# Expert layers in four parts instead of three, x loaded in pieces, and the table cleared inside the power layer

**Trace summary.** The page is one execution under the profiler, slowest core; times in us unless marked ns, Lnnn a source line. Parts: engine busy times, 40 slices in busy tenths (PEclk is TensorE's granted clock), DMA queues, the critical chain, the costliest instruction groups (busy, mean ns, idle before and its releaser), DMA issues. The chain is left out here.

```text
span 3442.7 us, 61108 instructions
## 1 busy us (share of the span) xinstructions
PE 2529.3 (73%) x17102; PEld 2163.2 (63%) x17102; DVE 1999.7 (58%) x7175; ACT 1382.2 (40%) x4097; POOL 886.2 (26%) x884
## 2 busy tenths in 40 slices
PE   1873999356579489999998589944530898958777
PEld 1763989345579477777776489944430674437777
DVE  3676355343635878888887624444458793336623
ACT  0531777211169352222222156635641563223433
POOL 0115764400063400000000476362212231022100
PEclk9985999667579799999999599976765899968899
DMA  5130444200424222333331233321100121000034
GB/s 199 55 105 37 135 127 110 78 14 0 107 90 125 71 96 90 113 109 132 127 115 55 66 114 113 95 79 45 37 18 11 68 97 59 0 15 0 0 120 128
DMA packets 243762, 271.71 MB, mean 79 GB/s; under 512 B 41284, under 2 KB 193860, under 8 KB 243524
## 3 DMA queue, kind: packets, MB, share of 16 engines
q1 hardware_dynamic: 221764, 222.66, 20.5%
q0 software_dynamic: 21760, 46.18, 4.4%
HBM read 183.81 MB, written 81.27 MB: 77 GB/s over the span
## 5 line engine op out<-in xcount | busy, mean ns | idle before, releaser
L654 ACT ACTIVATE top_hidden<-top_ps_up,top_b_up 128x128 f32<-128x128 f32 x960 | 274.8, 369 | 102.8 <-PE top_ps_up L583 97.1
L1522 PE MATMUL _scan_ps_reset_candidate<-x,ident 128*128 128x256 f32 (+1 forms) x822 | 260.8, 402 | 1.8 <-PEq L84 1.8
L583 PE MATMUL top_ps_up<-top_rows_t,top_w_up_here 128*128 128x128 f32 x1920 | 259.1, 279 | 0.8 <-ACT top_rows_t L637 0.7
L591 PE MATMUL top_ps_out<-top_w_down,top_hidden 128*128 x1920 | 253.5, 275 | 1.9 <-DVE top_out L823 1.8
L532 POOL DMA_INDIRECT top_rows_back<-sorted_out,top_slot x192 | 189.1, 985 | 207.7 <-DMA sorted_out<-top_out 125.7
L583 PEld LDWEIGHTS top_ps_up<-top_rows_t,top_w_up_here 128*128 128x128 f32 x1920 | 237.9, 195 | 2.2 <-ACT top_rows_t L637 1.6
L591 PEld LDWEIGHTS top_ps_out<-top_w_down,top_hidden 128*128 128x128 f32 x1920 | 233.6, 192 | 2.6 <-issue 2.6
L510 POOL IOTA top_expert_number_int<- 128x8 int32 x2 | 0.3, 138 | 903.2 <-POOLq L84 903.2
L823 DVE TENSOR_TENSOR top_out<-top_ps_out,top_b_down 128x128 f32<-128x128 f32 x240 | 69.6, 290 | 228.2 <-PE top_ps_out L591 226.1
L583 PE MATMUL glu_ps_up<-glu_rows_t,glu_w_up_here 128*128 128x128 f32 x1408 | 190.8, 279 | 7.3 <-DVE glu_hidden L813 4.6
L583 PEld LDWEIGHTS glu_ps_up<-glu_rows_t,glu_w_up_here 128*128 128x128 f32 x1408 | 173.3, 194 | 10.4 <-ACT glu_rows_t L637 8.6
(11 more groups left out here) (487 smaller groups left out, 6771.3 us busy)
## 6 DMA issues: line engine op xcount, KB each, us to landing
recur_adj_adj<-adj_band_scaled SPq DMA_DIRECT2D x32, 896.0 KB, 4.6
slice_weights<-make_sw SPq DMA_DIRECT2D x32, 512.0 KB, 2.6
spread_sw<-slice_weights SPq DMA_DIRECT2D x32, 512.0 KB, 3.6
recur_scan_push_adj<-in_push_adj SPq DMA_DIRECT2D x62, 256.0 KB
top_rows<-sorted_in SPq DMA_DIRECT2D x120, 128.0 KB
sorted_out<-top_out SPq DMA_DIRECT2D x120, 128.0 KB
recur_adj_adj<-in_far_adj SPq DMA_DIRECT2D x28, 512.0 KB, 4.3
sorted_in<-table_zeros SPq DMA_DIRECT2D x20, 576.0 KB
```

Of the source, the lines that this page charges most:

```text
L583: last = nc.tensor.matmul(ps_u[n % 2][:, c * P:(c + 1) * P], w_here[n % 2][:, c * P:(c + 1) * P], g_t[n % 2][:], start=True, stop=True)
L591: last = nc.tensor.matmul(ps_o[n % 2][:, 0:D], hid[n % 3][:, c * P:(c + 1) * P], wd[:, bass.ds(expert[n] * (HC * D) + c * D, D)], start=c ...
L654: last = nc.scalar.activation(hid[n % 3][:, c * P:(c + 1) * P], ps_u[n % 2][:, c * P:(c + 1) * P], ACT.Relu, bias=bu[:, bass.ds(expert[n] ...
L1522: return nc.tensor.matmul(out, lhs, rhs, start=start, stop=stop, skip_group_check=True)
```

**Old kernel.**

| | glu (E=16, top 2) | second expert layer (E=8, top 1) | third expert layer (E=8, top 2) |
|---|---|---|---|
| tiles of rows | 176 | 88 | 152 |
| scatters | 279.4 to 443.4 | 940.5 to 1021.3 | 1924.1 to 2087.5 |
| last table ready | 329.6 | 976.3 | 1964.4 |
| first row tile transposed | 345.9 | 977.1 | 1989.0 |
| last down product | 631.5 | 1152.6 | 2280.5 |
| gathers | 451.3 to 673.8 | 1047.3 to 1182.8 | 2103.6 to 2322.9 |

**Computes.**

```python
x = x + _L0_gnn_ref(_layernorm(x), adj, ...)   # powers of the adjacency, 4 of them
x = x + _L0_ffn_ref(_layernorm(x), ...)        # 16 experts, top 2, silu(y w1) * (y w2), then w3
x = x + _L1_gnn_ref(_layernorm(x), adj, ...)
x = x + _L1_ffn_ref(_layernorm(x), ...)        # 8 experts, top 1, ReLU, capacity 1.25
x = x + _L2_gnn_ref(_layernorm(x), adj, ...)
x = x + _L2_ffn_ref(_layernorm(x), ...)        # 8 experts, top 2, ReLU
x = x + _L3_gnn_ref(_layernorm(x), adj, ...)
x = x + _L3_ffn_ref(_layernorm(x), ...)
```

**Change tried.** x is loaded by eight DMAs, and VectorE computes each piece's moments when that piece has landed; the statistics stage uses them. The table is cleared by 16 larger stores, one in each turn of the power layer, from a buffer that the load stage sets to zero; the table has 24 * 8 * 128 rows instead of 20 * 9 * 128. The expert layers have four parts of 12, 20, 20 and 12 tiles instead of three of 24, 24 and 16, so 192, 96 and 160 tiles of rows, and the routing of part 3 comes behind that of part 2; ScalarE's and TensorE's order of routing is written for four parts. The loop over the tiles and the rule that places the additions in it are as before.

```diff
--- before.py
+++ after.py
@@ -113,14 +113,26 @@
 
 def load_inputs(nc, core, x):
 
+
+    PIECES = 8
+    EACH = TILES // PIECES
     with Stage(nc, "load") as st:
-        loaded = st.sem("x_loaded")
+        loaded = [st.sem(f"x_loaded{k}") for k in range(PIECES)]
         zeroed = st.sem("identity_zeroed")
         with st.block() as block:
             @block.sync
             def _(sp):
-                sp.dma_start(core.x[:], x.rearrange("b (h p) d -> p (b h) d", p=P)).then_inc(loaded, 16)
-                sp.wait_ge(loaded, 16)
+                for k in range(PIECES):
+                    some = x[k * EACH // HALVES:(k + 1) * EACH // HALVES, :, :]
+                    sp.dma_start(core.x[:, k * EACH:(k + 1) * EACH, :], some.rearrange("b (h p) d -> p (b h) d", p=P)).then_inc(loaded[k], 16)
+
+            @block.vector
+            def _(dve):
+                nc.vector.memset(core.zeros[:], 0.0)
+                for k in range(PIECES):
+                    dve.wait_ge(loaded[k], 16)
+                    for t in range(k * EACH, (k + 1) * EACH):
+                        nc.vector.bn_stats(core.parts[:, t, :], core.x[:, t, :])
 
             @block.gpsimd
             def _(pool):
@@ -169,7 +181,14 @@
                 nc.scalar.activation(root[:], root[:], ACT.Sqrt).then_inc(rooted, 1)
 
 
+TURNS = 4
+UP = 512
+ROWS_MAX = 24 * 8 * P
+CLEARED = B // 2
+
+
 def power_graph_block(nc, core, adj_t, w_t, conv_w, conv_b):
+
 
     POWERS = 4
     SLOPE = 0.2
@@ -192,7 +211,8 @@
         rinv_ready, acc_ready, x_added = [st.sem(n, CREDIT) for n in ("rinv_ready", "sum_ready", "x_added")]
         cur_added = [st.sem(f"powers_added{s}", CREDIT) for s in range(2)]
         own = st.sem("vector_steps")
-        passed = st.sem("pool_passed")
+        passed, cleared = st.sem("pool_passed"), st.sem("rows_cleared")
+        rows = core.sorted_in.rearrange("n d -> (n d)").rearrange("(a p f) -> a p f", a=CLEARED, p=P)
         with st.block() as block:
             @block.sync
             def _(sp):
@@ -204,6 +224,8 @@
 
                         sp.wait_ge(prod[POWERS - 1], freed(i * 2 + s))
                         sp.dma_start(a_t[s][:], adj_t[i * 2 + s, :, :].rearrange("(h p) n -> p h n", p=P)).then_inc(adj_loaded[s], 16)
+                    sp.dma_start(rows[i, :, :], core.zeros[:]).then_inc(cleared, 16)
+                sp.wait_ge(cleared, 16 * CLEARED)
 
             def loop(eng, turn):
 
@@ -327,39 +349,7 @@
                 loop(dve, turn)
 
 
-TURNS = 4
-UP = 512
-ROWS_MAX = 20 * 9 * P
-
-
-def start_tables(nc, core, st):
-
-    PART = 9 * P
-    zeros = st.sb("zeros", [P, PART])
-    zeroed, written = st.sem("zeros_ready"), st.sem("table_written")
-    pieces = ROWS_MAX * D // (P * PART)
-    flat = core.sorted_in.rearrange("(a p r) d -> a p (r d)", a=pieces, p=P)
-    with st.block() as block:
-        @block.vector
-        def _(dve):
-            nc.vector.memset(zeros[:], 0.0).then_inc(zeroed, 1)
-
-        @block.sync
-        def _(sp):
-            sp.wait_ge(zeroed, 1)
-            for a in range(pieces):
-                sp.dma_start(flat[a, :, :], zeros[:]).then_inc(written, 16)
-    return written, 16 * pieces
-
-
-def finish_tables(nc, st, written, count):
-    with st.block() as block:
-        @block.sync
-        def _(sp):
-            sp.wait_ge(written, count)
-
-
-PARTS = (24, 24, 16)
+PARTS = (12, 20, 20, 12)
 STARTS = tuple(sum(PARTS[:p]) for p in range(len(PARTS)))
 LARGEST = max(PARTS)
 ROUTED = 4
@@ -595,11 +585,12 @@
                 pe.wait_ge(gate_loaded, 32)
                 route(0, None)
                 pe.wait_ge(upto_ready, 1)
-                route(1, 3)
+                route(1, 1)
                 route(2, 2)
-                count(2)
+                route(3, 2)
+                count(3)
                 pe.wait_ge(weights, 16 * weight_loads)
-                pe.wait_ge(table_ready, 3)
+                pe.wait_ge(table_ready, len(PARTS))
                 expert = experts_at(pe, 0)
                 transpose_rows(0)
                 transpose_rows(1)
@@ -659,20 +650,28 @@
                     act.wait_ge(variance, k + 1)
                     nc.scalar.activation(root[:, a:b], root[:, a:b], ACT.Sqrt).then_inc(rooted, 1)
 
+                def keep(a, b):
+                    for n in range(a, b):
+                        keep_y_t(n)
+
+                first, second, third = FIRST_GROUP[1:]
                 root_of(0, 0, STARTS[1])
-                for n in range(4):
-                    keep_y_t(n)
+                keep(0, first - 1)
                 root_of(1, STARTS[1], STARTS[2])
-                for n in range(4, FIRST_GROUP[2]):
-                    keep_y_t(n)
+                keep(first - 1, first + 1)
                 exp_of(0)
-                root_of(2, STARTS[2], TILES)
-                for n in range(FIRST_GROUP[2], GROUPS_ROUTED):
-                    keep_y_t(n)
+                keep(first + 1, second - 1)
+                root_of(2, STARTS[2], STARTS[3])
+                keep(second - 1, second + 2)
                 exp_of(1)
+                keep(second + 2, third - 1)
+                root_of(3, STARTS[3], TILES)
+                keep(third - 1, third + 2)
                 exp_of(2)
+                keep(third + 2, GROUPS_ROUTED)
+                exp_of(3)
                 act.wait_ge(weights, 16 * weight_loads)
-                act.wait_ge(table_ready, 3)
+                act.wait_ge(table_ready, len(PARTS))
                 expert = experts_at(act, 0)
                 if act_copies:
                     copy_w(0)
@@ -689,7 +688,7 @@
                             copy_w(n + 2)
                     if n + 1 < QT:
                         gate(n + 1)
-                root_of(3, 0, TILES)
+                root_of(len(PARTS), 0, TILES)
 
             @block.vector
             def _(dve):
@@ -895,8 +894,12 @@
                 normalise(2)
                 choose(1)
                 assign(1)
+                moments(3)
+                normalise(3)
                 choose(2)
                 assign(2)
+                choose(3)
+                assign(3)
                 if not gated:
                     dve.wait_ge(weights, 16 * weight_loads)
                 expert = {} if gated else experts_at(dve, 0)
@@ -933,9 +936,9 @@
                     for j in range(ended, TILES + 2):
                         combine(j)
                 v.engine_nop().then_inc(parts_done, 1)
-                dve.wait_ge(parts_done, 4)
+                dve.wait_ge(parts_done, len(PARTS) + 1)
                 variance_of(0, TILES)
-                inverse_root(3, 0, TILES)
+                inverse_root(len(PARTS), 0, TILES)
 
 
 JOINTS = 25
@@ -2774,12 +2777,10 @@
         core.inv = nc.dram_tensor("adj_scale", (N + BAND + 1, B), F32, kind="Internal").ap()
         core.band = nc.dram_tensor("adj_band_scaled", (N, BAND * B), F32, kind="Internal").ap()
         core.sw = nc.dram_tensor("slice_weights", (B, P, HALVES * INNER), F32, kind="Internal").ap()
-        load_inputs(nc, core, a["x"])
-        with Stage(nc, "table") as table:
-            written = start_tables(nc, core, table)
-            layernorm_statistics(nc, core, "norm0")
+        with nc.sbuf_tensor("zeros", [P, ROWS_MAX * D // (P * CLEARED)], F32) as core.zeros:
+            load_inputs(nc, core, a["x"])
+            layernorm_statistics(nc, core, "norm0", parts_known=True)
             power_graph_block(nc, core, a["adj_t"], a["L0_gnn_W_t"], a["L0_gnn_conv_w"], a["L0_gnn_conv_b"])
-            finish_tables(nc, table, *written)
         expert_block(nc, core, "glu", a["L0_ffn_w12"], a["L0_ffn_w3"], a["L0_ffn_gate_w"], a["L0_ffn_gate_b"])
         grouped_graph_block(nc, core, a["adj_t"], a["L1_gnn_W1"], a["L1_gnn_b1"], a["L1_gnn_W2"], a["L1_gnn_b2"],
                             a["L1_gnn_fusion_w"], a["pair_mask"], a["row_mask"])
```

**Outcome.** Run time went up by 0.79%.

The changed kernel took 3470.15 us (median of 5 runs, 3462.78 to 3476.6), the kernel before 3441.4 us (3440.5 to 3443.09): a ratio of 1.0079, 95% interval 1.0062 to 1.0097, slower by 28.7 us. The profiled execution took 3463.65 us with a span of 3462.1 us, 19.4 us over the span before.

A forecast was written before the change was run, and what follows sets the result against it. Bounds: one DMA queue at the start, then tables before TensorE starts and VectorE's in-order wait for GpSimd's gathers. Sum -39 + (23 - 6 - 10 + 24) + (15 + 9 - 5) + (15 - 13 - 10 + 30) = +33, rounded to +29: 3471 us, range 3435 to 3500.

The forecast's parts named there:

- a start 39 us shorter: Before the power layer: statistics end near 22 us, first normalising at about 32 us instead of 71.3, minus 39 us.
- more tiles of rows: Expert layers: a fourth part adds 16, 8 and 8 tiles, plus 23, 15 and 15 us.
- a later or earlier first tile: TensorE's first tile in the three expert layers, once all tables stand: minus 6, plus 9, minus 13 us.
- a shorter tail: End of the expert layers: last part gathers four token tiles fewer, minus 10, minus 5, minus 10 us.
- a new wait of VectorE: First and third expert layers: VectorE's first addition awaits GpSimd's gathers, behind all scatters; 24 and 30 us, none in second.
- A clearing store of 786 KB in a turn of 9.6 us should hide: Power layer: one clearing store per turn was to cost no time.
- The strongest rival: Expert layers: TensorE runs through VectorE's wait or recovers it, without those 54 us about 3418 us; only faster overall given, 0.18.
- The fourth round of choosing and assigning: Routing ahead of TensorE's first tile in each expert layer: a fourth choose-and-assign adds about 9 us.

**Why the prediction was right.**

The forecast was 3471 us, slower, and the kernel took 3470.15 us against 3441.4 us. Its sum was +33 us, rounded down to +29: a start 39 us shorter, more tiles of rows, a later or earlier first tile, a shorter tail, and a new wait of VectorE for 54 us. The main cause of the slower time is that wait, and the runs show it: with four parts kept and only the first part's additions put 22 tiles later in the two top-2 layers, the kernel took 3402.6 us, 67.5 us less. Direction and main cause were forecast rightly. That the number came out to 1 us is luck, as the last paragraph of this section shows.

**The start, forecast -39 us: right in kind, with one step wrong.** The first normalising of the power layer came at 29.2 us instead of 71.3, 42 us earlier, against 39 forecast. "A clearing store of 786 KB in a turn of 9.6 us should hide" failed: the store is issued right behind the two adjacency loads and shares their time, so that they land after 3.7 us instead of 2.9, TensorE waits longer for them (16.7 us in total over 151 us of turns, before 10.0 us) and a turn takes 10.24 us. With the store issued only behind the turn's second products a turn took 9.72 us. That leaves 34 us by the changed kernel's trace. With the old three parts and the new start the kernel took 3401.1 us against 3440.9 before, 40 us; in its trace the first expert layer begins 37 us earlier than before.

**The new wait, forecast +24, +30 and none: right in kind and place.** GpSimd gathers only behind all of its scatters. In the first expert layer its last scatter began at 396.6 us and the first gather at 397.9 us, but VectorE had come to the first addition at 376.5 us and stood there for 25.3 us; TensorE was idle for 23.7 us. In the kernel before, the first part had 24 tiles, and its first addition came up at 455.5 us, 4 us behind the first gather (451.3 us), and waited for 0.2 us; no wait for gathered rows was longer than 6.7 us. In the third expert layer the wait was 39.1 us on VectorE and 38.3 us on TensorE, 9 us over the forecast of 30. Counted from the layer's first moments, VectorE came to the addition 1.5 us earlier than forecast and the gathers began 1.7 us later, the gap forecast between the two had been 32 us and was taken as 30, and the first gathered rows were added only 3.8 us behind the start of their gather (2074.4 and 2078.2 us), a step for which the forecast had no term. It was missing in the first layer too, where VectorE's arrival, 4.8 us later than forecast in the layer, hid it. The second layer, with half the scatters (64), has no such pause: its longest wait for gathered rows was 2.8 us. In the first layer two instructions of VectorE that TensorE needed, a product for the next down projection and the eviction of the last one, went at 402.0 and 402.3 us, right behind the addition at 401.7, though their inputs were there at 378.7 us. The Trainium skill, in "PSUM — Partial Sum Buffer", section "Engine vs sequencer instructions", says that the queues of ScalarE, VectorE and GpSimd are strictly first in, first out; the trace agrees by these two rows. Around each pause the granted clock was lower (0.60 and 0.57 in it, 0.70 and 0.71 in the 8 us at its end, 1.00 behind them), which by estimate cost up to 2.4 us more each: the layers became 26 and 41 us shorter when pauses of 24 and 38 us went. The Trainium skill, in "TensorE: Matmul & The Clock Gate", section "What's actually happening", says that "the default state is throttled, and activity releases the throttle"; the 0.60 in the pause against 1.00 in the same stretch without it agrees.

**The strongest rival, that TensorE makes the pauses up later, at about 3418 us, fell.** It would have needed something that runs on during a pause and saves waits later; but in the pause GpSimd is still scattering, and no gather is got ahead. Without the pauses the time was 3402.6 us, and VectorE's waits for gathered rows fell in sum from 80.8 to 58.6 us and from 64.3 to 22.8 us.

**More tiles, first tile and tail, forecast +7, +19 and -8 us: too dear, mostly in the routing.** These are the sums of the three layers without the pause. With the additions later the layers differ from before by +1.6 (440.4 against 438.8 us), +10.5 (291.8 against 281.3) and -15.7 us (421.5 against 437.2).

- The fourth round of choosing and assigning was forecast at 9 us. In the changed kernel the last table stood 6.8, 3.2 and 3.9 us later in its layer than before (94.6 to 101.4, 74.8 to 78.0 and 78.7 to 82.6 us from the first moments), and TensorE's first tile moved by -8.5, +3.2 and -19.8 us, not by -6, +9 and -13 us.
- The additional tiles, forecast at 23, 15 and 15 us, made the stretch from the first row tile to the last down product 20.2, 14.3 and 14.0 us longer (with the additions later).
- The last gather came 32.2, 23.0 and 32.5 us behind the start of the last product of the layer, before 42.3, 30.2 and 42.4 us: 10, 7 and 10 us off, against 10, 5 and 10 us forecast.

So four parts as such come out even: 3402.6 us with them and late additions, 3401.1 us with three parts and the same start.

**The sum came out because errors cancelled.** Unrounded it was +33 us, 72 in the layers and -39 at the start. By the traces it was +28 us: 62.5 in the layers and -34 at the start. First tiles, additional tiles and tails were forecast some 22 us too dear (15, 5 and 2 us), the pauses 13 us too cheap (54 against the 67 us by which the two layers became shorter without them), and the start's gain 5 us too large. The last 4 us came by rounding down, on the ground that gathers already hold VectorE up in the first layer. Without the long wait its waits for gathered rows were 55.5 us there in the changed kernel (80.8 - 25.3), against 68.2 us before, which fits; that this is what made the additional tiles cheaper is not shown. And the five runs of the changed kernel are themselves 14 us apart (3462.78 to 3476.6 us).

**What to carry to other kernels.**

Where an engine works in order and its programme places an addition "n tiles behind the part", that number sets where it meets another engine; after each change of part sizes, work out anew when either side gets there, because an early arrival stops everything that stands behind it (here an addition that came up 25.3 and 39.1 us too early kept TensorE idle for 23.7 and 38.3 us). A smaller first part starts TensorE earlier, but it brings the first addition forward as well, while the other side (here 128 scatters of 1.27 us before the first gather) does not get shorter. And a transfer that is moved "under" a loop is not free because it fits into a turn: issued right behind the loop's own loads it made a turn 0.6 us longer (10.24 against 9.6 us), issued later 0.1 us (9.72 us), though the kernel's time with it issued later, 3464.1 us, is not clear of the 3470.2 us without.

**What the runs showed that had not been expected.**

- The clearing stores held the start up by the pace at which the DMA moved them, it seems, and not by the cost of issuing: SyncE was held for 23.7 us over 20 stores (1.18 us each), while a single larger store in the changed kernel took 0.37 us of it. Their 11.8 MB went out at about 405 GB/s from 22 to 51 us, and the engines waited at the barrier until 45.6 us, behind the last issue (44.9 us). No run tests this apart.
- The stretches outside the start and the three expert layers, whose code is the same, were 9 us shorter in the changed kernel's profile than in the one before (2041.6 against 2050.4 us); in those of the three experiments they were 2046.8, 2048.5 and 2046.1 us. So differences of some 9 us between whole spans of single profiles are not read here. The cause is open.
